# A graph-attention layer on eight cores: pair ends, one comparison unit, the bias row, the last output piece and an early weight load are rearranged

## The edit

- `finish` of a pair that ends at a join runs in a later item of the chunk (over 3, and over 6 where the item has masks to make); in the last 12 units it runs one item later.
- Unit 54's eight comparisons go from item 130 to items 126, 127 and 128; the first mask of units 55, 56 and 57 is made at the end of items 124, 126 and 127.
- Both parts of the bias lie in one operand of 33 rows (row 0 and row 32, zeros between), so one matmul adds it.
- `project_out` of the first row tile: pieces 0 to 5 go behind units 55, 57 and 59 in twos (before: three each behind 55 and 59).
- The last row tile is cut into 512, 384 and 128 columns.
- At the start the first piece of W is loaded ahead of the second half of tile 1, and the order of the splits, takes and statistics around it is changed; later splits of W are done by VectorE one item later.
- The row of the second weight buffer grows from 260 to 264 elements.

```diff
-VROW = 136
+VROW, WROW = 136, 264
+BIAS_ROWS, LO_ROW = 33, 32
-AT_ONCE = 11
+AT_ONCE, ROOT_BEHIND = 11, 6
-    ROOTS.setdefault(q if i < AT_ONCE else q + 1, []).append(i)
+    ROOTS.setdefault(q if i < AT_ONCE and i != ROOT_BEHIND else q + 1, []).append(i)
-PIECES = [...] + [(IT - 1, 0, BANK), (IT - 1, BANK, 3 * BANK // 2), (IT - 1, 3 * BANK // 2, D)]
+OUT_BEHIND = {UNITS - 2 * NB - 1: (0, 1), UNITS - NB - 3: (2, 3), UNITS - NB - 1: (4, 5)}
+PIECES = [...] + [(IT - 1, 0, BANK), (IT - 1, BANK, D - P), (IT - 1, D - P, D)]
-LATE_COMPARED = {52: 118, 55: 120, 53: 121, 56: 122, 57: 124, 54: 130, 58: 132, ...}
+PARTS_COMPARED = {54: ((126, (7, 0, 1, 2, 3)), (127, (4, 5)), (128, (6,)))}
+LATE_COMPARED = {52: 118, 55: 120, 53: 121, 56: 122, 57: 124, 58: 132, ...}
+ONES_AHEAD = {124: 55, 126: 56, 127: 57}
-WA_AT = {n + 2: c for n, (c, k) in W_AT.items() if k == K - 1 and c < NP}
+WA_AT = {n + 3: c for n, (c, k) in W_AT.items() if k == K - 1 and c < NP}
-        wy = sb("wy", [P, 2, K, COLS[1]], F16)
+        wy = sb("wy", [P, 2, K, WROW], F16)
...
@@ sync: the start @@
-                load_x(1)
+                sp.dma_start(x_in[:, 1, 0:D // 2], x[P:2 * P, 0:D // 2]).then_inc(x1_begun, 16)
+                load_w(0)
+                sp.dma_start(x_in[:, 1, D // 2:D], x[P:2 * P, D // 2:D]).then_inc(x_loaded[1], 16)
...
@@ sync and gpsimd: the bias @@
-                        sp.dma_start(bias, b_out.rearrange("(a d) -> a d", a=1)).then_inc(bias_loaded, 16)
+                        sp.wait_ge(bias_zeroed, 1)
+                        for row in (0, LO_ROW):
+                            sp.dma_start(bias[row:row + 1, :], b_out.rearrange("(a d) -> a d", a=1)).then_inc(bias_loaded, 16)
+                        pool.memset(bias, 0.0).then_inc(bias_zeroed, 1)
...
@@ tensor: project_out @@
-                            for x in range(2):
-                                pe.matmul(o, ones_row[:], bias_parts[:, x, cols], start=x == 0, stop=False)
+                            pe.matmul(o, ones_row[:], bias_parts[:, cols], start=True, stop=False)
@@ scalar: the start @@
-                take_hi(0, 0)
                 split_hi(0, 0)
+                take_hi(0, 0)
                 take_hi(0, 1)
+                split_hi(0, 1)
                 root(1)
-                split_hi(0, 1)
                 norm(1)
...
@@ vector: the start @@
                 spread(0)
+                half(1, 0)              # bn_stats of the first half of tile 1
+                split_lo(0, 0)
+                take_lo(0, 0)
                 spread(1, at_once=False)
-                take_lo(0, 0)
-                split_lo(0, 0)
+                split_lo(0, 1)
                 scales(1)
                 take_lo(0, 1)
...
@@ vector: the loop over items @@
                     if n and n % T == 0:
                         tops(n // T - 1)
+                        differences(n // T - 1)
                         if q is not None:
                             take_y(q)
                             take_b(q)
-                        differences(n // T - 1)
...
                     for v in MASKED[n]:
                         masks(v)
+                    if n in ONES_AHEAD:
+                        ones(ONES_AHEAD[n])
...
-                    if ended is not None and ended % 2:
-                        finish(ended // 2)
-                    ended = None
-                    if owed is not None and n % T and n % T != T - 1:
+                    if later is not None:
+                        finish(later // 2)
+                    later, ended = ended if ended is not None and ended % 2 else None, None
+                    if owed is not None and 3 < n % T < T - 1 and (n % T > 6 or not MASKED[n]):
                         finish(owed)
                         owed = None
...
-                    c, k = W_AT.get(n - 1, (0, 0))
+                    c, k = W_AT.get(n - 2, (0, 0))
```

More of the change, by code:

```diff
@@ L153, in scale_slots @@
     return slice(scale_slot(SCALES[i][0]), scale_slot(SCALES[i][0]) + len(SCALES[i]))
-PIECES = [(t, 0, D) for t in range(IT - 1)] + [(IT - 1, 0, BANK), (IT - 1, BANK, 3 * BANK // 2), (IT - 1, 3 * BANK // 2, D)]
+OUT_BEHIND = {UNITS - 2 * NB - 1: (0, 1), UNITS - NB - 3: (2, 3), UNITS - NB - 1: (4, 5)}
+PIECES = [(t, 0, D) for t in range(IT - 1)] + [(IT - 1, 0, BANK), (IT - 1, BANK, D - P), (IT - 1, D - P, D)]
 FIRST_COMPARED = {0: range(16, 24), 1: range(18, 26), 2: [28 + j // 2 for j in range(BLK)], 4: (24, 25, 26, 26, 27, 27, 28, 30)}
 FIRST_COMPARED[3] = [T + 2] * BLK
-LATE_COMPARED = {52: 118, 55: 120, 53: 121, 56: 122, 57: 124, 54: 130, 58: 132, 59: 133, 60: 135, 61: 136, 62: 137, 63: 139}
+PARTS_COMPARED = {54: ((126, (7, 0, 1, 2, 3)), (127, (4, 5)), (128, (6,)))}
+LATE_COMPARED = {52: 118, 55: 120, 53: 121, 56: 122, 57: 124, 58: 132, 59: 133, 60: 135, 61: 136, 62: 137, 63: 139}
 def plan():
@@ L187, in plan @@
                 compared[n].append((u, j))
+        elif u in PARTS_COMPARED:
+            for n, js in PARTS_COMPARED[u]:
+                compared[n] += [(u, j) for j in js]
         else:
@@ L197 @@
 ITEMS, AT, COMPARED, MASKED, MADE = plan()
-COMPARE_ORDER = [u for parts in COMPARED for u, j in parts if j == BLK - 1]
+FIRST_J, LAST_J = {}, {}
+for parts in COMPARED:
+    for u, j in parts:
+        FIRST_J.setdefault(u, j)
+        LAST_J[u] = j
+COMPARE_ORDER = [u for parts in COMPARED for u, j in parts if j == LAST_J[u]]
 TAIL = Q
+ONES_AHEAD = {124: 55, 126: 56, 127: 57}
+ONES_ORDER = []
+for n in range(len(ITEMS)):
+    ONES_ORDER += [u for u in MASKED[n] if u not in ONES_AHEAD.values()] + [ONES_AHEAD[m] for m in (n,) if m in ONES_AHEAD]
 ADJ_AT = tuple(2 + 24 * n // 15 for n in range(ADJ_CHUNKS))
@@ L316, in build_program @@
         a_prod = sb("a_prod", [P, CH[0], DH])
-        ones_row = sb("ones_row", [1, P], F16)
+        ones_row = sb("ones_row", [BIAS_ROWS, P], F16)
         stats = sb("stats", [P, 2, 6])
@@ L367, in build_program @@
         r_sb = (hT_f[:, 0:D], hT_f[:, D:2 * D], hT_f[:, 2 * D:3 * D], wy_f[:, 0:D])
-        bias = seq_y3[0:1, 0:D]
-        bias_parts = seq_y3[0:1, D:2 * D].bitcast(F16).rearrange("p (x d) -> p x d", x=2)
+        bias = seq_y3[0:BIAS_ROWS, 0:D]
+        bias_parts = seq_y3[0:BIAS_ROWS, D:3 * D // 2].bitcast(F16)
         acc = ps("acc", [P, IT, BANK])
@@ L376, in build_program @@
         o_ps = (yb[:, 0:2, :], xT[:, 0:2, :], acc[:, 0:2, :])
-        o_last = (acc[:, 2:3, :], acc[:, 3:4, 0:BANK // 2], yb[:, 0:1, 0:BANK // 2])
+        o_last = (acc[:, 2:3, :], acc[:, 3:4, 0:BANK - P], yb[:, 0:1, 0:P])
         def o_of(i):
@@ L402, in build_program @@
         w_loaded = [sem(f"w_loaded{n}") for n in range(len(FIRST_KS))]
-        x_begun = sem("x_begun")
+        x_begun, x1_begun = sem("x_begun"), sem("x1_begun")
         w_later, a_loaded = sem("w_later"), sem("a_loaded")
@@ L433, in build_program @@
         shares_made, weighted, hid_made = sem("shares_made"), sem("weighted"), sem("hid_made")
-        bias_loaded, bias_hi_made, bias_made = sem("bias_loaded"), sem("bias_hi_made"), sem("bias_made")
+        bias_zeroed, bias_loaded, bias_hi_made, bias_made = sem("bias_zeroed"), sem("bias_loaded"), sem("bias_hi_made"), sem("bias_made")
         own_loaded = [sem(f"own_loaded{t}") for t in range(IT)]
@@ L510, in load_own @@
                 def load_own(t):
-                    sp.wait_ge(m1_made, UNITS - NB + t + 1)
+                    sp.wait_ge(m1_made, ONES_ORDER.index(UNITS - NB + t) + 1)
                     sp.dma_start(own[t], x[t * P:(t + 1) * P, :]).then_inc(own_loaded[t], 16)
@@ L521, in _ @@
                 sp.dma_start(x_in[:, 0, D // 2:D], x[0:P, D // 2:D]).then_inc(x_loaded[0], 16)
-                load_x(1)
+                sp.dma_start(x_in[:, 1, 0:D // 2], x[P:2 * P, 0:D // 2]).then_inc(x1_begun, 16)
+                load_w(0)
+                sp.dma_start(x_in[:, 1, D // 2:D], x[P:2 * P, D // 2:D]).then_inc(x_loaded[1], 16)
                 for n, a in enumerate((a1, a2)):
                     sp.dma_start(a_rows[:, n * DH:(n + 1) * DH], a.rearrange("(o d) -> o d", o=1)).then_inc(a_loaded, 16)
-                for n in range(len(FIRST_KS)):
+                for n in range(1, len(FIRST_KS)):
                     load_w(n)
@@ L548, in _ @@
                     if n == 3 * T + 4:
-                        sp.wait_ge(prod_made, products_of(1))
-                        sp.dma_start(bias, b_out.rearrange("(a d) -> a d", a=1)).then_inc(bias_loaded, 16)
+                        sp.wait_ge(bias_zeroed, 1)
+                        for row in (0, LO_ROW):
+                            sp.dma_start(bias[row:row + 1, :], b_out.rearrange("(a d) -> a d", a=1)).then_inc(bias_loaded, 16)
                     c, k = W_AT.get(n - 3, (0, 0))
@@ L601, in _ @@
                 for c in range(1, NP):
+                    if c == NP - 1:
+                        pool.wait_ge(prod_made, products_of(1))
+                        pool.memset(bias, 0.0).then_inc(bias_zeroed, 1)
                     top_of_all(c)
```

(54 more changed lines are left out.)

## The computation

```python
# x [4096, 1024], adj [4096, 4096] of 0 and 1, 16 heads of 64, float32
h = jnp.maximum(_layernorm(x, axis=-1), 0.0)
seq = (h @ W_seq).reshape(N, H, DH)
score1 = jnp.einsum('nhd,d->hn', seq, a1)
score2 = jnp.einsum('nhd,d->hn', seq, a2)
scores = leaky_relu(score1[:, :, None] + score2[:, None, :], negative_slope=0.2)
scores = scores + (1.0 - adj)[None, :, :] * -65500.0
attn = softmax(scores, axis=-1)
hidden = jnp.einsum('hij,jhd->ihd', attn, seq).reshape(N, D)
return x + elu(hidden @ W_out + b_out)
```

## The kernel as it stood

| | before |
|---|---|
| time, median of 3 runs | 677.38 us (677.30 to 677.82) |
| the profiled execution: time, span of its slowest core | 676.56 us, 674.8 us |
| TensorE busy | 659.7 us (98%) |
| VectorE busy | 537.8 us (80%) |
| ScalarE busy | 521.0 us (77%) |
| chain that ended last, by engine | PE 87%, DVE 6%, DMA 2%, issue 2%, ACT 2% |
| granted TensorE clock, all eight cores | 0.997 to 1.0 |
| slices 1, 2 of 40 (16.9 us each), PE busy tenths | 6, 9 |
| last slice, PE busy tenths | 7 |

### Its profile

One profiled execution on the slowest core, in us unless ns is written; L12 is line 12 of the kernel. 1 busy time (PEld: TensorE's weight loads), 2 busy tenths in 40 slices (PEclk: granted clock), 3 DMA queues, 4 the chain that ended last, 5 costly groups with the idle time before them and its releaser, 6 DMA issues.

```text
span 674.8 us, 18813 instructions; the slowest of 8 cores (672.4 to 674.8 us)
## 1 busy us (share of the span) xinstructions
PE 659.7 (98%) x7732; PEld 570.3 (85%) x7732; DVE 537.8 (80%) x1081; ACT 521.0 (77%) x912; POOL 73.7 (11%) x45
## 2 busy tenths in 40 slices
PE   6999999999999999999999999999999999999997
PEld 4566666666999999999999999999899999689854
DVE  7897888888897898798469999854989784699836
ACT  5564668887798989898659997971998889589614
POOL 0136545564000000000000000000000000000000
PEclk9999999999999999999999999999999999999999
DMA  8999998962453342443343545371666695000303
GB/s 245 322 311 317 281 278 271 339 225 95 126 158 111 95 111 85 121 102 103 97 125 112 153 137 153 110 221 62 173 170 208 172 211 184 1 18 27 101 1 124
DMA packets 30362, 105.57 MB, mean 156 GB/s; under 512 B 3381, under 2 KB 3893, under 8 KB 30150
## 3 DMA queue, kind: packets, MB, share of 16 engines
q1 hardware_dynamic: 30278, 104.38, 51.9%
HBM read 85.46 MB, written 18.91 MB: 155 GB/s over the span
## 4 chain that ended last, share of the span: by engine, by line
PE 87%; DVE 6%; DMA 2%; issue 2%; ACT 2%; SPq 0%; DVEq 0%; ACTq 0%
PE acc L699 31%; PE yb L617 15%; PE yb L619 15%; PE yb L618 15%; PE acc L612 2%; PE xT L612 2%; DMA hT<-hT_by_tile 1%; DVE prod L1136 1%; DMA vals<-w_seq 1%; PE acc L682 1%; PE acc L683 1%; PE acc L684 1%; DVE vals L1144 1%; DVE m L1109 1%; DVE acc_sb L1185 1%
## 5 line engine op out<-in xcount | busy, mean ns | idle before, releaser
L835 ACT ACTIVATE m<-arow,bs 128x512 int8<-128x512 f32 x480 | 306.0, 710 | 24.7 <-PE acc L699 18.9
L699 PE MATMUL acc<-vals,m 128*128 128x130 f16 x3968 | 242.3, 220 | 0.0
L699 PEld LDWEIGHTS acc<-vals,m 128*128 128x128 fp8e4 x3968 | 234.5, 98 | 1.7 <-issue 0.2
L617 PE MATMUL yb<-wy,hT 128*128 128x260 f16 (+1 forms) x512 | 133.6, 261 | 2.7 <-DVE bs L1042 1.6
L619 PE MATMUL yb<-wy,hT 128*128 128x260 f16 (+1 forms) x512 | 133.2, 260 | 0.0
L618 PE MATMUL yb<-wy,hT 128*128 128x260 f16 (+1 forms) x512 | 132.9, 260 | 0.0
L617 PE MATMUL yb<-wx,hT 128*128 128x195 f16 (+1 forms) x416 | 115.6, 278 | 3.7 <-DVE wx L1019 2.9
L619 PE MATMUL yb<-wx,hT 128*128 128x195 f16 (+1 forms) x416 | 115.5, 278 | 0.0
L618 PE MATMUL yb<-wx,hT 128*128 128x195 f16 (+1 forms) x416 | 115.5, 278 | 0.0
L1144 DVE SCALAR_TENSOR_TENSOR vals<-vals,prod 128x520 f16<-128x520 f16 x128 | 83.6, 695 | 15.2 <-ACT vals L854 14.9
L854 ACT ACTIVATE vals<-prod 128x520 f16<-128x520 f32 x128 | 74.5, 633 | 4.4 <-DVE prod L1136 4.2
(11 more groups left out here) (192 smaller groups left out, 897.3 us busy)
## 6 DMA issues: line engine op xcount, KB each, us to landing
hT<-hT_by_tile SPq DMA_DIRECT2D x87, 512.0 KB, 4.3
seq_y<-x SPq DMA_DIRECT2D x31, 512.0 KB, 10.1
hT_by_tile<-hT SPq DMA_DIRECT2D x20, 512.0 KB, 7.8
m<-adj SPq DMA_DIRECT2D x12, 512.0 KB, 10.3
arow<-a_by_head SPq DMA_DIRECT2D x16, 256.0 KB, 6.3
wst<-w_out SPq DMA_DIRECT2D x8, 512.0 KB, 5.9
hT_by_tile<-prod SPq DMA_DIRECT2D x6, 512.0 KB, 9.1
hT_by_tile<-hid SPq DMA_DIRECT2D x6, 512.0 KB, 7.5
```

The costliest lines, as they stand in the source:

```text
L617: pe.matmul(y, left[:, 0, k, :], hi[:, k, c0:c1], start=k == 0, stop=False)
L699: i = pe.matmul(acc[:, it, m * 2 * DC:(m + 1) * 2 * DC], mask[:, j, it * P:(it + 1) * P], vals[:, u % V_SLOTS, j, m, 0:2 * DC], start=b == ...
L835: i = act.activation(m1s[m1_slot(u)][:, j, :].bitcast(I8), arow[:, h % AROW_SLOTS, :], ACT.Sign, bias=bs[:, h, b * BLK + j:b * BLK + j + 1])
```

## Forecast, written ahead of the run

TensorE was taken to bound the kernel, busy 659.7 of 674.8 us. Terms 2.0 + 1.3 + 0.5 + 0.3 = 4.1 us, less 0.3 us swallowed, gave 673.6 us, between 671.5 and 676.4 us.

## Timing with the edit

About level: a run takes 0.2% less time than it did.

| | before | after |
|---|---|---|
| time, median of 15 runs each, taken in turns | 677.48 us | 676.27 us |
| ratio after / before | | 0.998, 95% interval 0.9973 to 0.9987 |
| profiled execution: span of the slowest core | 674.8 us | 674.6 us |
| spans of the eight cores | 672.4 to 674.8 us | 669.7 to 674.6 us |
| granted clock of the eight cores | 0.997 to 1.0 | 0.990 to 1.0 |

The change is faster by 1.2 us, about a third of the 3.8 us forecast. In the profiled executions the fastest core gained 2.7 us and the slowest 0.2 us, and the spread goes with the clock.

The account below looks back on a forecast made before the run.

Parts of the forecast that it names:

- Joins, 2.0 us by moving the pair ends: At the two joins: moving the 2.6 us pair end should take most of TensorE's 2.4 us of waits, 2.0 us.
- Start, 0.5 us: At the start: split weights land earlier by the transfer they overtake, counted as 0.5 us of 2.9 us of waits.
- Bias and last piece, 1.3 and 0.3 us: Output projection: eight bias pairs lose one matmul each, 1.3 us counted; end operations run on 128 columns, 0.3 us.
- Nothing swallowed in the last units: Last units: the prediction took off 0.3 us for gains that these units would swallow.
- The way to the other side: Last units: delayed pair ends and early masks hold up nearly full VectorE, near 679 us; chance of slower 0.08.

Follow-up runs that it names:

- the later execution of the changed kernel: The changed kernel run again unchanged, against the kernel before, on the second chip of the experiments: 674.8 us, ratio 0.9982.

## Afterwards

### Why the prediction was mostly wrong

**The main cause.** The forecast was 3.8 us less, and the time fell by 1.2 us. The shortfall has two causes of about the same size. First, the changed kernel lets TensorE's clock fall on some of its eight cores, and the slowest core sets the time. In the later runs of both kernels on one chip the fastest core of an execution went from 672.7 to 670.0 us, 2.7 us less, the slowest only from 674.4 to 673.0 us, 1.4 us less: the clock took 1.3 us. 39 of the 64 core spans of the changed kernel were at a granted clock of 0.997 or less, 2 of 152 in the kernel before. With the pair ends and the start put back none of 32 was, the fastest core stayed (669.6 us), and the time fell from 674.8 to 673.3 us. The prediction noted the full clock of the kernel before and took it for granted. Second, at full clock the gain was 2.7 us and not 3.8 us: 0.3 us instead of 2.0 us at and behind the joins and nothing instead of 0.5 us at the start, made up in part by 0.7 us in the last units, where the prediction took off 0.3 us. In the first measurement's profiled execution some cores also ran at a clock of 0.81 in the output projection; the gain was as small in later runs whose trace shows none of that (ratio 0.9982, first measurement 0.998), so it is not needed for the result, though what it cost in the first measurement can't be separated.

**Joins, 2.0 us by moving the pair ends: right behind the second join, wrong behind the first.** The step was that a pair end of 2.6 us of VectorE, longer than the wait at the join, takes the wait along when it moves, and that the place which receives it has room. In the kernel before TensorE waits 0.8 us near 361 us and 1.6 to 1.7 us near 481 us. With all else of the change and the pair ends where they were, it waits 0.4 us near 361 us, 0.4 us near 380 us and 1.4 us near 481 us; in the changed kernel 0.3 us near 369 us, 1.9 us near 380 us and nothing near 481 us. So the move took away the 1.4 us behind the second join and made 1.5 us behind the first, next to nothing in sum. What the joins did gain came by another edit: computing the differences ahead of the tile's take brings the first products 0.85 us forward, and that edit alone shortened the stretches with the joins as the whole change did (38.4 to 37.5 us, 100.7 to 99.9 us). Behind the first join the time of VectorE that the move set free did not reach TensorE, since VectorE then waited for ScalarE's high parts. VectorE of the changed kernel, core 7:

```profile
341.51 0.42 DVE L1069 TENSOR_SCALAR seq_y<-yb 128x256 f32<-128x256 f32 x1 [1.82 <-PE yb L640]
...
343.87 1.30 DVE L1160 SCALAR_TENSOR_TENSOR prod<-seq_y,ex 128x520 f32<-128x520 f32 x2
...
354.93 1.31 DVE L1168 SCALAR_TENSOR_TENSOR vals<-vals,prod 128x520 f16<-128x520 f16 x2 [1.20 <-ACT vals L872]
...
360.88 1.31 DVE L1168 SCALAR_TENSOR_TENSOR vals<-vals,prod 128x520 f16<-128x520 f16 x2 [1.23 <-ACT vals L872]
...
364.52 1.22 DVE L1209 TENSOR_TENSOR acc_sb<-acc_sb,F 128x1024 f32<-128x1024 f32 x1
```

It is idle for 1.20 and 1.23 us ahead of the low parts, waiting for ScalarE (0.26 us before), and then does the pair end anyway, at 363.7 us, where it has no slack until the sums near 380 us. There TensorE waits: 28.8 us from head 6 to 7, 27.3 us with the pair end put back. Between heads 10 and 11, behind the second join, it is 32.7 us, and 34.2 us with the pair end put back. From head 5 to head 11 the whole change gained 0.3 us at full clock (199.3 to 199.0 us), not 2.0 us. The differences alone gained 0.9 us in this stretch (198.4 us); with the whole change but the pair ends where they were it is 198.9 us, so 0.5 us is lost to other parts, which no run isolates.

**The clock behind that wait: missed.** Behind the wait of 1.9 to 2.0 us near 380 us the clock fell to 1.2 GHz on 3, 2 and 5 of 8 cores in three profiled executions, and each of these cores took 1.6 us longer (30.4 against 28.8 us); the others had the same wait and lost nothing by the clock. With the later splits of W put back the same loss lies in waits of 1.4 us and 0.8 us, ten us apart, and the clock fell at neither on any of 8 cores; nor did it fall at the wait of 1.6 to 1.7 us near 481 us in the kernel before. The Trainium skill, TensorE: Matmul & The Clock Gate (Part 1), says that the gate's default is the lower clock and that activity releases it. The trace agrees at the start: on core 1 of the later execution of the changed kernel the first matmuls of 128 columns begin 0.21 us apart, and from 7.8 us on 0.11 us apart.

**Start, 0.5 us: wrong.** The step was that the first piece of W lands earlier by the transfer that it overtakes. It did not: over the eight cores of an execution it landed at 9.2 us in the median, 9.0 us in the kernel before, though it was issued 0.6 to 0.8 us earlier. What moved is the second half of tile 1, which now stands behind it in the queue: it landed at 9.8 us, where the whole tile had landed at 7.6 us. Its statistics ran at 10.29 us (core 4, at full clock) instead of right behind the first half's, which began at 7.64 us (core 3 of the kernel before). Head 0 ended at the same time at full clock. TensorE was busy for 2.12 of the 3 us from 12 us on, 2.53 us before (the same two cores), and 11 of 32 cores with the new start fell to half clock there (3 of 40 with the old one). On these 11 head 0 ended at 201.1 to 203.0 us, on the others with the new start at 199.8 to 201.2 us. With the start put back the kernel took 674.2 us where the unchanged one took 674.8 us on another chip. Which of the reordered steps makes the falls is not isolated.

**Bias and last piece, 1.3 and 0.3 us: right.** The two parts alone, on the kernel before, gained 1.7 us: 0.4 us between heads 12 and 13 and 1.3 us behind the last head. Of the latter 0.8 us lies ahead of TensorE's last matmul and 0.5 us behind it, so the bias gave about 1.2 us and the shorter last piece about 0.5 us. The bias takes 0.32 us of the chain where the pair of matmuls took 0.53 us, and the last operations run on 128 columns, 0.29 us where they took 0.42 us. TensorE, then the end, on core 4:

```profile
578.14 0.39 PE L701 MATMUL xT<-seq_y,ones_row 33*128 33x512 f16 x1
578.46 0.39 PE L702 MATMUL xT<-seq_x,hidT_first 128*128 128x512 f16 x1
```

```profile
667.00 0.29 DVE L1342 SCALAR_TENSOR_TENSOR wy<-yb,adjT 128x128 f32<-128x128 f32 x1 [0.21 <-ACT wst L981]
...
667.41 0.29 DVE L1346 SCALAR_TENSOR_TENSOR wy<-wy,wst 128x128 f32<-128x128 f32 x1
```

**Nothing swallowed in the last units.** The prediction took off 0.3 us; head 13 to 15 instead gained 0.7 us (41.4 to 40.7 us), in every kernel with the changed order of the last units and in neither of the two that add single parts to the kernel before, so by the earlier comparisons, masks, later pair ends or the spread pieces, not told apart.

**The way to the other side**, that moved pair ends fall on a VectorE without slack and turn the gain into a loss, had the right mechanism and the wrong place: it cost 1.5 us near 380 us, not in the last units, and was offset behind the second join.

### What to carry to other kernels

Work moved away from a wait helps only if the place that receives it has slack. The same move took away a wait of 1.4 us at one join and made one of the same size at the other, where VectorE had no slack for some 17 us. Look also at what the freed engine would wait for next. A load that is issued earlier need not land earlier when many are under way; look at what it pushes back. In a program on several cores price every wait of TensorE twice, once for its length and once for the clock that it may cost on some core, since the slowest core is the time. Here 2.2 us of waiting in two pieces cost no clock in the one profiled execution that has them, and gathered into one wait it did on 10 of 24 cores. Compare kernels stage by stage on cores at full clock, and then count the cores that are not.

### What the runs showed of the hardware

A granted clock of 0.81, between the two levels, appeared in the first profiled execution of the changed kernel, in the dense matmuls of the output projection: on cores 6 and 7 for 10.4 and 9.5 us from 661 us on, while cores 4 and 5 of the same die kept 1.0. On the other die all four cores had it, for 3.5 us from 587 to 589 us on and for 7.1 us (cores 0 and 1) or 4.1 us (cores 2 and 3) from 661 to 664 us on. Stretches of core 6 (its 0.79 includes 0.9 us at half clock at the end) and of core 4:

```profile
661.00:672.00 11.00, 7.85 (x54) 0.79 0.32 121
```

```profile
661.00:670.00 9.00, 5.66 (x50) 1.00 0.31 117
```

It cost 0.7 to 1.3 us from head 15 to the end (29.4 to 30.1 against 28.7 us). None of the seven profiled executions of the experiments, on two chips, showed it, that of the changed kernel included. The Trainium skill, TensorE: Matmul & The Clock Gate (Part 1, its note on the peak-current limiter), gives 13/16 as a third clock for dense matmuls on three or more cores of a die, and says that it takes the whole die: the figure agrees (0.8125 in the records), the whole die does not, since on one die it came on two cores of four, and all eight cores ran the same dense matmuls without it in the later execution. Why it came in the one stays open.
